# Expert tiles of two 64-token halves, each with its own expert, in TensorE's two column halves

## The diff under test

A tile still has 128 slots, but it is made of two halves of 64 slots, and each half belongs to one expert. `route` counts in halves of 64: there are at most 96 halves, 48 tiles. For each tile, the first half's products (64 stationary columns, the left column half of the array) read the resident weights of the first half's expert; the second half's products (the right column half) read a copy of the weights of the second half's expert from buffers `up_b` and `down_b`, which VectorE fills from the resident weights, two buffers of each. The steps now handle two tiles at a time, and the rings have six buffers.

```diff
-TILES = (T * K + E * (P - 1)) // P
-RING = 8
+HALF = P // 2
+HALVES = (T * K + E * (HALF - 1)) // HALF + 1
+TILES = HALVES // 2
+RING = 6
...
-            dve.tensor_scalar(tiles_c, counted_c, 7, None, ALU.logical_shift_right).then_inc(step, 1)
+            dve.tensor_scalar(tiles_c, counted_c, 6, None, ALU.logical_shift_right).then_inc(step, 1)
...
         @block.vector
+            def expert_of(s):
+                return dve.value_load(S["tile_expert"][0:1, bass.ds(s * 2 + 1, 1)], min_val=0, max_val=E)
+
+            def up_weights(n, u, t):
+                s, v = n * RING + 2 * u + t, t % 2
...
+                e = expert_of(s)
+                if from_tile(n, u, t, 2):
+                    dve.wait_ge(gu_ps, s - 1)
+                dve.tensor_copy(up_b[:, v, :], S["w_gu"][:, bass.ds(e, 1), :].rearrange("p a n -> p (a n)")
+                                ).then_inc(up_ready, 1)
+
+            def down_weights(n, u, t):
+                s, v = n * RING + 2 * u + t, t % 2
+                e = expert_of(s)
+                if from_tile(n, u, t, 2):
+                    dve.wait_ge(y_ps, s - 1)
+                for f, w in enumerate((S["w_d1"], S["w_d2"])):
+                    dve.tensor_copy(down_b[:, v, f * D:(f + 1) * D], w[:, bass.ds(e, 1), :].rearrange("p a n -> p (a n)")
+                                    ).then_inc(down_ready, 1)
+
             def step(n, u):
...
+                for t in (0, 1):
+                    if in_range(n, u, t):
+                        product(n, u, t)
+                    if in_range(n, u, t + 2):
+                        up_weights(n, u, t + 2)
+                for t in (-2, -1):
+                    if in_range(n, u, t):
+                        y_copy(n, u, t)
+                for t in (0, 1):
+                    if in_range(n, u, t):
+                        down_weights(n, u, t)
...
         @block.tensor
+            halves = [slice(0, HALF), slice(HALF, P)]
...
-            def gate_up(s, n, u, e):
+            def gate_up(n, u, t):
...
+                e = expert_of(s)
                 pe.wait_ge(x_ready, s + 1)
+                pe.wait_ge(up_ready, s + 1)
...
                 for f in range(DH):
-                    mm = pe.matmul(ps_gu[u % 2][:, 0:2 * I], xt[:, u % 2, f * P:(f + 1) * P],
-                                   S["w_gu"][:, bass.ds(e, 1), f * 2 * I:(f + 1) * 2 * I],
-                                   start=(f == 0), stop=(f == DH - 1))
+                    part = slice(f * 2 * I, (f + 1) * 2 * I)
+                    for q, w in zip(halves, (S["w_gu"][:, bass.ds(e, 1), part], up_b[:, v, part])):
+                        mm = pe.matmul(ps_gu[v][q, 0:2 * I], xt[:, v, f * P + q.start:f * P + q.stop], w,
+                                       start=(f == 0), stop=(f == DH - 1), tile_position=(0, q.start),
+                                       skip_group_check=True)
                 mm.then_inc(gu_ps, 1)
...
-            def down(s, n, u, e):
+            def down(n, u, t):
+                s, v = n * RING + 2 * u + t, t % 2
+                e = expert_of(s)
                 pe.wait_ge(ht_ready, s + 1)
+                pe.wait_ge(down_ready, (s + 1) * 2)
...
-                pe.matmul(ps_y[u % 2][:, 0:D], ht[:, u % 2, 0:P], S["w_d1"][:, bass.ds(e, 1), :],
-                          start=True, stop=False)
-                pe.matmul(ps_y[u % 2][:, 0:D], ht[:, u % 2, P:D], S["w_d2"][:, bass.ds(e, 1), :],
-                          start=False, stop=True).then_inc(y_ps, 1)
+                for f, resident in enumerate((S["w_d1"], S["w_d2"])):
+                    part = slice(f * D, (f + 1) * D)
+                    for q, w in zip(halves, (resident[:, bass.ds(e, 1), :], down_b[:, v, part])):
+                        mm = pe.matmul(ps_y[v][q, 0:D], ht[:, v, f * P + q.start:f * P + q.stop], w,
+                                       start=(f == 0), stop=(f == DH - 1), tile_position=(0, q.start),
+                                       skip_group_check=True)
+                mm.then_inc(y_ps, 1)
...
             def step(n, u):
-                s = n * U + u
...
+                for t in (0, 1):
+                    if in_range(n, u, t):
+                        gate_up(n, u, t)
+                for t in (-2, -1):
+                    if in_range(n, u, t):
+                        down(n, u, t)
+                for t in (2, 3):
+                    if in_range(n, u, t):
+                        turn_x(n, u, t)
+                for t in (0, 1):
+                    if in_range(n, u, t):
+                        turn_h(n, u, t)
```

More of the change, by code:

```diff
@@ L73, in build @@
         put = sb("put", [P, TILES], I32)
-        tile_expert = sb("tile_expert", [1, TILES], I32)
+        tile_expert = sb("tile_expert", [1, HALVES], I32)
         mix = sb("mix", [P, NT, K])
@@ L263, in route @@
     row_f = small[:, 456:456 + TILES]
-    empty = small[:, 520:520 + TILES]
-    ended = small[0:E, 584:584 + TILES]
+    empty = small[:, 504:504 + TILES]
+    ended = small[0:E, 552:552 + HALVES]
     counted_c = small[0:E, 648:649].bitcast(I32)
@@ L364, in _ @@
             dve.wait_ge(cum_ps, 1)
-            dve.tensor_scalar(counted_c, ps_all[0:E, E:E + 1], float(P - 1), float(P), ALU.add,
+            dve.tensor_scalar(counted_c, ps_all[0:E, E:E + 1], float(HALF - 1), float(HALF), ALU.add,
                               ALU.max).then_inc(step, 1)
             n[0] += 1
-            then(dve.tensor_scalar(counted, ps_all[:, 0:E], float(P - 1), float(P), ALU.add, ALU.max))
-            dve.tensor_scalar(tiles_c, counted_c, 7, None, ALU.logical_shift_right).then_inc(step, 1)
+            then(dve.tensor_scalar(counted, ps_all[:, 0:E], float(HALF - 1), float(HALF), ALU.add, ALU.max))
+            dve.tensor_scalar(tiles_c, counted_c, 6, None, ALU.logical_shift_right).then_inc(step, 1)
             n[0] += 1
-            then(dve.tensor_scalar(tiles_of, counted, 7, None, ALU.logical_shift_right))
+            then(dve.tensor_scalar(tiles_of, counted, 6, None, ALU.logical_shift_right))
             dve.tensor_copy(tiles_cf, tiles_c).then_inc(col_ready, 1)
@@ L378, in _ @@
             then(dve.scalar_tensor_tensor(out=V["slot_of"], in0=first_slot.unsqueeze(1).broadcast_to([P, NT, E]),
-                                          scalar=float(P), in1=ps_cum[:, 0:NT * E].rearrange("p (j e) -> p j e", e=E),
+                                          scalar=float(HALF), in1=ps_cum[:, 0:NT * E].rearrange("p (j e) -> p j e", e=E),
                                           op0=ALU.mult, op1=ALU.add))
@@ L384, in _ @@
             dve.wait_ge(col_ps, 1)
-            dve.tensor_tensor(ended, S["count"][0:E, 0:TILES], ps_col[0:E, 0:1].broadcast_to([E, TILES]),
+            dve.tensor_tensor(ended, S["count"][0:E, 0:HALVES], ps_col[0:E, 0:1].broadcast_to([E, HALVES]),
                               ALU.is_ge).then_inc(later_ready, 1)
@@ L404, in _ @@
             dve.wait_ge(row_ps, 1)
-            dve.tensor_scalar(S["tile_expert"][:], ps_row[0:1, 0:TILES], float(E - 1), None, ALU.min)
+            dve.tensor_scalar(S["tile_expert"][:], ps_row[0:1, 0:HALVES], float(E - 1), None, ALU.min)
             dve.wait_ge(pair_ps, NT)
@@ L547, in _ @@
             pe.wait_ge(later_ready, 1)
-            pe.matmul(ps_row[0:1, 0:TILES], S["ones"][0:E, 0:1], ended, start=True, stop=True).then_inc(row_ps, 1)
+            pe.matmul(ps_row[0:1, 0:HALVES], S["ones"][0:E, 0:1], ended, start=True, stop=True).then_inc(row_ps, 1)
             def pairs(j):
@@ L571, in expert_tiles @@
     W = carve(S["work"][:, NT * D:], [
-        ("xg", (RING, D)), ("y", (RING, D)), ("xt", (2, D)), ("gated", (2, I)), ("h", (2, D)), ("ht", (2, D))])
-    xg, xt, gated, h, ht, y = (W[n] for n in ("xg", "xt", "gated", "h", "ht", "y"))
+        ("xg", (RING, D)), ("y", (RING, D)), ("xt", (2, D)), ("gated", (2, I)), ("h", (2, D)), ("ht", (2, D)),
+        ("up_b", (2, DH * 2 * I)), ("down_b", (2, DH * D))])
+    xg, xt, gated, h, ht, y, up_b, down_b = (
+        W[n] for n in ("xg", "xt", "gated", "h", "ht", "y", "up_b", "down_b"))
     bank = S["bank"]
@@ L584, in expert_tiles @@
     y_ps, y_ready, h_zero = g("y_ps"), g("y_ready"), g("h_zero")
-    U, LAG = RING, RING + 3
-    WARM = 1 + max(a for a, b in GROUPS) // U
-    ROUNDS = (TILES - 1) // U
+    up_ready, down_ready = g("up_ready"), g("down_ready")
+    U, LAG = RING // 2, RING + 3
+    PAIRS = TILES // 2
+    WARM = 1 + max(a for a, b in GROUPS) // (2 * RING)
+    ROUNDS = (PAIRS - 1) // U
     def steps(eng, step, last, warm):
-        for s in range(warm * U):
-            step(s // U, s % U)
+        for k in range(warm * U):
+            step(k // U, k % U)
         with eng.Fori(warm, ROUNDS) as n:
@@ L597, in steps, with known, in_range, from_tile @@
                 step(n, u)
[L598 to L610, removed]
+        for k in range(ROUNDS * U, last):
+            step(k // U, k % U)
+    def known(n):
+        return isinstance(n, int)
+    def in_range(n, u, t):
```

(112 more changed lines are left out.)

## The computation

```python
T, D, I, E, K = 1024, 256, 192, 32, 4
xf = layernorm(x)                                   # [T, D]
top_vals, top_idx = top_k(xf @ router_w.T + router_b, K)
rw = softmax(top_vals) * 1.8                        # four experts for each token
for each token t and each of its experts e:         # 4096 pairs
    h = silu(xf[t] @ gate_w[e].T) * (xf[t] @ up_w[e].T)      # 192 wide
    routed[t] += rw[t, e] * (h @ down_w[e].T)
shared = the same with one expert that all tokens use
x = x + 0.5 * (routed + shared)
```

## Baseline

| | |
|---|---|
| time, median of 3 runs | 831.69 us (825.99 to 832.02) |
| the profiled execution: its time / its span | 828.97 us / 827.2 us |
| TensorE busy | 618.3 us (75%) |
| VectorE busy | 418.4 us (51%) |
| ScalarE busy | 292.0 us (35%) |
| GpSimd busy | 378.9 us (46%) |
| granted TensorE clock, mean | 0.79 of full speed |
| expert stages: first gather to last copy of a result | 64.5 to 241.8 us and up to 800.7 us |

### Its profile

How to read it: one execution, slowest core, us unless ns; L and a number is a source line. 1 busy time by engine, 2 the same in 40 slices (tenths; PEclk the granted TensorE clock), 3 DMA queues, 4 the chain that set the end, 5 groups by cost and what they waited for, 6 DMA issues and landing times. The chain is left out here.

```text
span 827.2 us, 25878 instructions
## 1 busy us (share of the span) xinstructions
PE 618.3 (75%) x8376; PEld 468.2 (57%) x8377; DVE 418.4 (51%) x1742; ACT 292.0 (35%) x1086; POOL 378.9 (46%) x549
## 2 busy tenths in 40 slices
PE   4986999999961993146666666416888999999960
PEld 4764777777741542146666666414666777777740
DVE  4651223322327339368888888895662222233326
ACT  1421333333310442146666666413422333333320
POOL 4265777777530006012222222190156777777630
PEclk8797999999985996555555555556799999999995
DMA  7994222233108110451110100110101322233207
GB/s 262 355 363 137 90 88 86 84 90 71 29 1 282 57 58 13 81 75 25 25 25 25 26 15 17 33 39 0 52 1 48 93 88 86 88 88 80 37 1 254
DMA packets 55432, 69.69 MB, mean 84 GB/s; under 512 B 26294, under 2 KB 47510, under 8 KB 54304
## 3 DMA queue, kind: packets, MB, share of 16 engines
q1 hardware_dynamic: 39216, 37.55, 15.1%
q0 software_dynamic: 12096, 24.95, 11.1%
q10 hardware_dynamic: 4080, 6.69, 2.3%
HBM read 52.35 MB, written 24.90 MB: 93 GB/s over the span
## 5 line engine op out<-in xcount | busy, mean ns | idle before, releaser
L704 PE MATMUL bank<-w_gu,work 128*128 x504 | 187.7, 496 | 2.7 <-ACT work L666 2.5
L1292 PE MATMUL bank<-work 32*32 32x16 f32 x6112 | 121.4, 227 | 70.4 <-ACT work L1215 46.4
L1292 PEld LDWEIGHTS bank<-work 32*32 32x32 f32 x6112 | 111.0, 152 | 80.8 <-issue 77.5
L626 POOL DMA_INDIRECT res_d<-work,put x126 | 127.2, 1010 | 59.3 <-DVE work L656 40.4
L620 POOL DMA_INDIRECT work<-xln_d,take x126 | 122.5, 972 | 45.6 <-issue 38.1
L649 DVE TENSOR_TENSOR work<-work,bank 128x192 f32<-128x192 f32 x126 | 44.6, 354 | 175.5 <-ACT work L675 175.5
L704 PEld LDWEIGHTS bank<-w_gu,work 128*128 128x128 f32 x504 | 94.9, 192 | 47.7 <-issue 8.9
L675 ACT ACTIVATE work<-bank 128x192 f32<-128x192 f32 x126 | 41.7, 331 | 220.6 <-PE bank L704 220.6
L656 DVE COPY work<-bank 128x256 f32<-128x256 f32 x126 | 53.5, 425 | 75.3 <-PE bank L726 75.3
L724 PE MATMUL bank<-w_d,work 128*128 x252 | 75.6, 382 | 0.7 <-DVE work L656 0.7
L726 PE MATMUL bank<-w_d,work 128*128 x252 | 75.0, 379 | 0.0
(11 more groups left out here) (211 smaller groups left out, 998.7 us busy)
## 6 DMA issues: line engine op xcount, KB each, us to landing
w_gu<-w_gu_in SPq DMA_DIRECT2D x3, 3456.0 KB, 25.4
work<-res_d SPq DMA_DIRECT2D x16, 512.0 KB, 7.1
w_d<-w_d_in SPq DMA_DIRECT2D x3, 1152.0 KB, 29.1
xln_d<-work SPq DMA_DIRECT2D x16, 128.0 KB, 1.8
work<-xln_d,take POOLq DMA_INDIRECT x126, 3.6
res_d<-work,put POOLq DMA_INDIRECT x126, 2.4
w_gu<-w_gu_in ACTq DMA_DIRECT2D x1, 1920.0 KB, 11.7
w_d<-w_d_in SPq DMA_DIRECT2D x3, 576.0 KB, 32.0
```

The lines of the kernel that those rows point to most:

```text
L626: pool.indirect_dma_start(S["res_d"], bass.IndirectOffsetOnAxis(ap=S["put"][:, s:s + 1], axis=0), y[:, s % RING, :], None, bounds_check=la ...
L704: mm = pe.matmul(ps_gu[u % 2][:, 0:2 * I], xt[:, u % 2, f * P:(f + 1) * P], S["w_gu"][:, bass.ds(e, 1), f * 2 * I:(f + 1) * 2 * I], start= ...
L1292: mm = pe.matmul(out[q, f], lhs[q, f], rhs[q, f], start=start and f == 0, stop=stop and f == 1, skip_group_check=True, tile_position=(b, b))
```

## Forecast, written ahead of the run

TensorE and GpSimd were taken as both full in the expert stages; 48 tiles at 2.85 us make 137 us against 164 us, 54 us less for both stages, so 832 - 54 = 778 us, range 752 to 850 us.

## Timing with the edit

Faster: a run takes 6.6% less time than it did.

The changed kernel takes 774.14 us (median of 4 runs, 773.38 to 774.90), the kernel before 829.32 us in the same comparison: a ratio of 0.934, 95% interval 0.931 to 0.937, 55.2 us less. The profiled execution took 773.86 us, its span is 772.1 us, against 827.2 us before.

The account below looks back on a forecast made before the run.

Parts of the forecast that it names:

- The main cause: Two expert stages: tiles cut from 63 to 48 each, from 164 us to 137 us a stage.
- The halves run side by side: TensorE, expert stages: both column halves stream at once, so a tile streams the same columns as before; called only half shown.
- one half after the other: TensorE, expert stages: halves run in turn, 5.0 us a tile, 241 us a stage, about 985 us; slower in all 0.26.
- A tile of 2.85 us instead of 2.60, for more instructions and for turning between whole and half array: TensorE, expert stages: doubled instructions and array turns twice a pair add an estimated 0.2 to 0.4 us a tile.
- VectorE at 2.57 us a tile, hidden with hardly any slack: VectorE, expert stages: weight copies add 1.8 us, giving 2.57 us a tile, hidden under TensorE's 2.8 to 3.0 us.
- The rest of the kernel stays as it is: Outside the two expert stages: no change in time, so only their 54 us comes off 832 us.
- The sum: Whole kernel: 48 x 2.85 = 137 us against 164 us a stage, 54 us for both, 832 - 54 = 778 us.
- GpSimd as a second full engine, with no stage below 48 x 2.61 = 125 us: Gathers, expert stages: GpSimd full beside TensorE, keeping 2.61 us a tile, so no stage falls below 125 us.

## Review

### Why the prediction was right, and which of its steps were not

It said 778 us and the time is 774.14 us, against 829.32 us before. The main cause was named rightly: an expert stage runs 48 tiles instead of 63. The kernel before with nothing but its count of tiles cut to 48 took 765.35 us, 64.2 us less than its 829.57 us; the changed kernel with 62 tiles took 841.98 us against 828.52 us, that is, slower. All of the gain is the count; the new form of a tile only costs. In the traces, cutting the old form to 48 tiles takes 77.9 us off the two stages (first to last copy of a result), and the new form puts 12.0 us back.

**The halves run side by side: right.** The prediction priced the contrary, one half after the other, at 985 us, and called it the strongest way to a slower kernel. The instructions of the two halves start within 0.01 us of each other, and the next pair follows after 0.32 us. Even with all instructions of one half put ahead of the other's, the kernel took 778.79 us. The 985 us itself was priced too high: it counted a tile's gate and up products as 1.45 us, the length in which the last instruction's end is included, while the work behind them started 1.29 us after them, and the down products as 0.97 us, where they took 0.87 us. By these starts it would be about 960 us. The Trainium skill says under "Key Properties" of its page "TensorEngine Tiling (Array Packing)" that tiles work independently and that weight loads and matmuls of different tiles can run in parallel; the trace agrees, for two 128x64 tiles in float32, and shows besides that the order in the program hardly matters.

**A tile of 2.85 us instead of 2.60, for more instructions and for turning between whole and half array: too large, and for a cause that is the smaller part.** From the first to the last copy of a result the mean tile takes 2.68 us against 2.56 us before, 0.12 us more; in the middle of a stage, without its faster end, 2.78 against 2.61 us, 0.17 us more. With whole-array products in the same order the mean is 2.63 us, so the halves themselves cost 0.05 us. The same page of the Trainium skill says that a change of tiling mode drains TensorE; no run shows a drain of its own, and the 0.05 us a tile, which holds two such changes for every two tiles and the doubled instructions, is all that both cost here. The other 0.07 us stays without halves, and without the copies the tile took 2.71 us. Much of it lies at the transposes: from the first transpose to the next product two tiles take 1.06 us with halves and 1.01 us with whole-array products, against 0.87 us before, in the mean of the first stage from 90 to 185 us. That the order by pairs causes it, in which the four transposes of tokens and the four of gated products stand together in front of the next product, is argued; no run undid it alone.

**VectorE at 2.57 us a tile, hidden with hardly any slack: right that it hides, the size wrong.** The prediction took 0.95 us for the copy of 768 columns and 0.42 us for each of 256, from copies out of PSUM and operations with two inputs. They take 0.60 and 0.30 us, so that VectorE has 0.35 + 0.42 + 0.60 + 0.60 = 1.97 us of work a tile (1.84 us busy, as neighbours overlap). Without the copies the kernel took 776.33 us: they cost nothing that can be measured. The Trainium skill, page "VectorE: DVE Perf Modes", section "Mode 2×_2P — use both read ports for one tensor", says that a float32 operation with one input runs at twice the pace when source and destination are both in SBUF, and not with an operand in PSUM; the trace agrees in kind: for the same 256 columns 297 ns in SBUF against 417 ns from PSUM, and 512 more columns in SBUF cost 306 ns, 0.60 ns each, where an operation with two inputs cost 1.05 ns for each column more (354 ns for 192, 1,226 ns for 1,024).

**"The rest of the kernel stays as it is": wrong, by 10.9 us.** At the end of each stage the combination starts 15 us after the last result is copied, not 9.6 us. GpSimd's drain behind the last scatter takes 7.90 us instead of 2.35 us. In the old form with 48 tiles it is the same to the nanosecond, in the new form with 56 tiles 9.21 us and with 62 tiles 1.86 us, so it comes with the count of tiles and with nothing else of the change. Why the count sets it so stays open, and so does whether it matters that the tiles beyond 48 are empty with this input.

**The sum came out by two errors that cancel, and so near a hit is luck.** The stages gave 65.9 us, not 54, for the most part because the new form was forecast to cost 0.25 us a tile, 24 us in all, and cost 0.12 us a tile, 10.9 us in all; the ends of the stages took 10.9 us back, which stood in no term.

**GpSimd as a second full engine, with no stage below 48 x 2.61 = 125 us: the engine rightly read, the floor not tested.** In the old form with 48 tiles a gather came every 2.62 us, from 83.60 to 175.17 us, with the 0.30 us between two issues and hardly more; behind the last gather a result came every 2.59 us, TensorE's pace. So both engines were full there, within 0.03 us. That this stage took only 120 us from the first copy of a result to the last does not break the floor: 12 gathers stood ahead of the first scatter, and from its first gather to its last scatter the stage took 139 us. In the changed kernel a tile takes 2.78 us in the middle of a stage, and before about every second scatter GpSimd waits for VectorE's copy of the result, mostly 0.49 us after the issue before instead of 0.30 us: there the floor did not bind.

### What to carry to other kernels

Where work is cut into padded groups, halve the group if the engine can run two halves side by side: the array then streams as long as before, and worst-case padding shrinks. Find out first which engine is full and how much slack the one has that gets the copies; here it had enough for 1.2 us more a tile. Behind a stage with indirect DMAs look for the drain at the end of the block, and see how it changes with the number of DMAs: here 56 tiles drained in 9.2 us and 62 in 1.9 us. More tiles only for a shorter drain did not pay, as each took 2.8 us more in each stage.

### What the runs showed of the hardware

- Two column halves of TensorE (128x64, float32) hold an order each: with one half's instructions all ahead of the other's in the program, the second still began 0.09 us after the first.
- GpSimd's drain after indirect DMAs does not grow steadily with their number: 7.90 us after 96, 9.21 us after 112, 1.86 us after 124, 2.35 us after 126, the same within 0.005 us in both stages of a kernel, and at 96 in two kernels of different form. The DMAs beyond 96 belong to empty tiles here, so number and contents were not varied apart.
- VectorE's float32 copies within SBUF hardly slowed GpSimd's indirect DMAs: a gather took 1.02 us in the mean, against 0.97 us before the change and 0.97 us in the changed kernel without the copies. The Trainium skill, page "SBUF — State Buffer", section "A bandwidth-pool intuition that's wrong (but worth ruling out)", tells of such a DMA that took about 3.1 us beside a copy of VectorE instead of 0.62 us; nothing of that size shows here, with copies of 0.6 us and less.
